# A router chain ahead of shared-expert products, a last quad of three tiles, and two waits and one addition placed differently

**Profiler page.** How to read it: one execution, slowest core, us unless ns; L and a number is a source line. 1 busy time by engine, 2 the same in 40 slices (tenths; PEclk the granted TensorE clock), 3 DMA queues, 4 the chain that set the end, 5 groups by cost and what they waited for, 6 DMA issues and landing times.

```text
span 400.2 us, 8791 instructions
## 1 busy us (share of the span) xinstructions
PE 373.9 (93%) x2646; PEld 340.0 (85%) x2647; DVE 270.2 (68%) x760; ACT 226.6 (57%) x471; POOL 223.7 (56%) x258
## 2 busy tenths in 40 slices
PE   2999999999999999998999979999999999999951
PEld 2889888898989888896878869999999999978851
DVE  4667597878878787675878734555565555524896
ACT  4863866659393847637373315667766677552210
POOL 4102415766576675756576400666766677762990
PEclk9999999999999999999999979999999999999986
DMA  8998341533507072956664757876555665366996
GB/s 268 386 288 255 146 183 56 223 122 129 216 27 292 23 290 94 401 217 237 211 227 141 233 132 221 268 230 186 167 184 168 192 187 173 110 242 251 413 406 271
DMA packets 43898, 84.72 MB, mean 212 GB/s; under 512 B 6617, under 2 KB 30814, under 8 KB 42336
## 3 DMA queue, kind: packets, MB, share of 16 engines
q1 hardware_dynamic: 36384, 66.94, 49.4%
q0 software_dynamic: 6912, 16.93, 11.4%
q10 hardware_dynamic: 576, 0.53, 0.4%
HBM read 46.06 MB, written 40.40 MB: 216 GB/s over the span
## 4 chain that ended last, share of the span: by engine, by line
PE 76%; DVE 7%; DMA 6%; issue 4%; POOL 4%; ACT 2%; SPq 1%; DVEq 0%; POOLq 0%; ACTq 0%
PE bank L1180 62%; PE bank L1405 4%; PE bank L1288 3%; PE bank L1187 3%; PE bank L1429 2%; POOL rows_by_expert L553 2%; DMA cx<-rows_by_expert 2%; DVE res_middle L1133 2%; DMA wv<-in_L_attn_Wv 1%; DMA y<-y_by_token 1%; POOL y_by_token L585 1%; DMA rows_by_expert<-xn,slot 1%; DVE res_early L1133 1%; DVE xn L945 1%; PE bank L1230 1%
## 5 line engine op out<-in xcount | busy, mean ns | idle before, releaser
L585 POOL DMA_INDIRECT y_by_token<-cy,dest x80 | 78.9, 986 | 57.4 <-ACT cy L788 30.8
L553 POOL DMA_INDIRECT rows_by_expert<-xn,slot x64 | 63.0, 985 | 21.6 <-issue 20.6
L618 ACT ACTIVATE xn<-x,shift,rstd 128x256 f32<-128x256 f32 (+1 forms) x64 | 33.2, 590 | 40.6 <-POOL shift L541 40.6
L1180 PE MATMUL bank<-we_hi,cxT_hi 128*128 x160 | 47.8, 299 | 1.3 <-DVE cxT_lo L820 1.3
L1180 PE MATMUL bank<-we_hi,cxT_lo 128*128 x160 | 46.0, 287 | 0.0
L1180 PE MATMUL bank<-we_lo,cxT_hi 128*128 x160 | 45.9, 287 | 0.0
L533 POOL TENSOR_SCALAR var_eps<-mean_var 128x4 f32<-128x4 f32 x16 | 3.8, 236 | 61.7 <-DVE mean_var L840 61.4
L1180 PE MATMUL bank<-v_hi,pT_hi 128*128 128x256 f32 x128 | 36.9, 288 | 0.0
L1180 PE MATMUL bank<-v_lo,pT_hi 128*128 128x256 f32 x128 | 36.1, 282 | 0.0
L1180 PE MATMUL bank<-v_hi,pT_lo 128*128 128x256 f32 x128 | 36.1, 282 | 0.0
L788 ACT ACTIVATE cy<-bank,gate 128x256 f32<-128x256 f32 x80 | 31.4, 475 | 6.0 <-PE bank L1180 3.5
(11 more groups left out here) (229 smaller groups left out, 1211.5 us busy)
## 6 DMA issues: line engine op xcount, KB each, us to landing
cx<-rows_by_expert SPq DMA_DIRECT2D x80, 130.0 KB
y<-y_by_token SPq DMA_DIRECT2D x16, 512.0 KB, 9.7
we_hi_dram<-we_hi_part SPq DMA_DIRECT2D x7, 768.0 KB, 3.9
x<-in_L_attn_x SPq DMA_DIRECT2D x8, 512.0 KB, 7.9
x_dram<-x SPq DMA_DIRECT2D x8, 512.0 KB, 3.2
x2T_dram<-x2T_a SPq DMA_DIRECT2D x3, 1024.0 KB
we_hi<-we_hi_dram SPq DMA_DIRECT2D x1, 3072.0 KB, 11.6
we_raw<-in_L_ffn_Wg SPq DMA_DIRECT2D x16, 128.0 KB, 3.4
```

The costliest lines, as they stand in the source:

```text
L553: g.indirect_dma_start(rows_by_expert, bass.IndirectOffsetOnAxis(ap=slot[par][:, c:c + 1], axis=0), xn2[par][:, c % NT, :], None).then_inc ...
L585: g.indirect_dma_start(y_by_token, bass.IndirectOffsetOnAxis(ap=dest[m][:, s:s + 1], axis=0), cy[m % 2][:, s, :], None, bounds_check=2 * T ...
L618: last = a.activation(dst[:, j, 0:D], src, ACT.Identity, bias=shift[k][:, j:j + 1], scale=rstd[k][:, j:j + 1])
L1180: last = t_.matmul(dst, l, r, start=(n == 0), stop=(n == 3 * len(terms) - 1))
```

**Old kernel.**

| what | before |
|---|---|
| median of 3 runs | 402.43 us (402.14 to 405.6) |
| the profiled execution | 402.35 us, its span 400.2 us |
| TensorE busy | 373.9 us (93%) |
| VectorE busy | 270.2 us (68%) |
| ScalarE busy | 226.6 us (57%) |
| GpSimd busy | 223.7 us (56%) |
| output scatters, 80 of them | 78.9 us on GpSimd, 0.986 us each |
| row scatters, 64 of them | 63.0 us on GpSimd, 0.985 us each |
| mean granted TensorE clock | 0.98 |

**Computes.**

```python
x = x + attn(layernorm(x))          # softmax((xWq)(xWk)^T) / 16 @ (xWv)
xf = layernorm(x)                   # 8 * 512 tokens of 256
shared = silu(xf @ Sg) * (xf @ Su) @ Sd          # hidden size 256
probs = softmax(xf @ Wr); topk_p, topk_i = top_k(probs, 2)
for each of the 16 experts:                      # hidden size 128
    acc += (silu(xf @ Wg) * (xf @ Wu) @ Wd) * cw[:, expert]
x = x + acc + shared
```

**Modification.**

- The last batch's logits and rank go ahead of shared-expert products on TensorE; ScalarE and VectorE follow in the same order. Part of the last batch's second normalisation goes from GpSimd to VectorE, and the low halves of the last two experts' weights are made in two pieces on GpSimd, one of them earlier.
- The last quad has three tiles on all engines, and 79 output scatters are waited for.
- Every output scatter waits for its own tile's scaled result, not for all four. In the last quad's step on TensorE the preceding quad's down products go before a product of the shared expert.
- The addition of expert results for the fourth early batch goes behind the last batch's gated products.

```diff
             sp.wait_ge(S["c_out0"], 32 * QUADS)
-            sp.wait_ge(S["c_out1"], 32 * QUADS)
+            sp.wait_ge(S["c_out1"], 32 * QUADS - 16)
...
             def scale_shift(i, k):
+                if k == 1 and isinstance(i, int) and i == B - 1:
+                    pool.wait_ge(S["xn2_ready"], i)
+                    hold(pm, 3 * i + 1)
+                    g.tensor_tensor(rstd[k][:, :], var_eps[k][:, :], minus_half[:, :], ALU.pow).then_inc(S[pm], 2)
+                    return
...
             def scatter(i, par):
-                hold("rt_slot", i + 1)
+                if isinstance(i, int) and i == B - 1:
+                    hold(f"scattered{par}", (i - par) * (8 * K * NT))
+                else:
+                    hold("rt_slot", i + 1)
...
                 hold("rt_best", 3 * i + 3)
+                if isinstance(i, int) and i == B - 1:
+                    hold("rt_slot", i + 1)
...
+            def lo_of_last_pair(h):
+                hold("we_h", B)
+                half = (LAST_PAIR.stop - LAST_PAIR.start) // 2
+                cols = slice(LAST_PAIR.start + h * half, LAST_PAIR.start + (h + 1) * half)
+                return g.tensor_tensor(we_lo[:, cols], we_raw[:, cols], we_hi[:, cols].bitcast(F32), ALU.subtract)
...
+                if not below(i, B - 1):
+                    lo_of_last_pair(0)
                 scale_shift(i, 1)
...
             batches(pool, step)
-            lo_of_experts(B - 1, we_hi[:, LAST_PAIR])
+            lo_of_last_pair(1).then_inc(S["we_l"], 1)
             scatter(B - 2, 0)
             scatter(B - 1, 1)
...
             def scatter_outputs(q, m, first=False, last=False):
-                hold("cyr", 4 * q + 4)
-                for s in range(4):
+                for s in range(3 if last else 4):
+                    hold("cyr", 4 * q + s + 1)
                     g.indirect_dma_start(y_by_token, ...
@@ ScalarE
             d_silu(1, 0)
+            logitsT(B - 1, at=0)
             d_silu(1, 1)
-            logitsT(B - 1, at=0)
+            gate_exp(B - 1)
             d_h(1)
-            gate_exp(B - 1)
@@ VectorE
             batches(dve, step)
-            d_mul(0, 0)
+            hold("mv1", B)
+            v_.tensor_scalar(var_eps[1][:, :], mean_var[1][:, :, 1], EPS, None, ALU.add).then_inc(S["pm1"], 1)
             route_rows(B - 2, at=1)
             route_b(B - 2, 0)
+            dve.wait_ge(S["pm1"], 3 * B)
+            v_.scalar_tensor_tensor(shift[1][:, :], mean_var[1][:, :, 0], -1.0, rstd[1][:, :], ALU.mult, ALU.mult)\
+                .then_inc(S["ln1"], 1)
+            d_mul(0, 0)
             d_mul(0, 1)
             x2T(B - 1, x2T_e)
             d_h(0)
             d_mul(1, 0)
+            route_a(B - 1, at=1)
             d_mul(1, 1)
-            route_a(B - 1, at=1)
-            d_h(1)
-            add_early(0)
             route_rows(B - 1, at=0)
             route_b(B - 1, 1)
             dve.wait_ge(S["rank_read"], B)
             v_.tensor_copy(row_end[0:1, :], next_row[0:1, :]).then_inc(S["row_end"], 1)
+            d_h(1)
+            add_early(0)
...
-            between = {EARLY + 2: [0], EARLY + 3: [3]}
-            behind = {EARLY + 2: [1, 2], EARLY + 3: [4]}
+            between = {EARLY + 2: [0]}
+            behind = {EARLY + 2: [1, 2], EARLY + 3: [3, 4]}
@@ TensorE
             T2(B - 1, 1)
-            d_gu(1, 1)
+            d_gu(1, 1, parts=[0])
             logitsT(B - 1, x2T_e, at=0)
+            d_gu(1, 1, parts=[1])
             pe.wait_ge(S["rank_read"], B - 1)
-            d_dn(0, between={2: lambda: logits(B - 1, at=1)})
-            d_gu(2, 0)
+            logits(B - 1, at=1)
+            d_dn(0)
             pe.wait_ge(S["logit_read"], B)
             rank(B - 1, at=0)
+            d_gu(2, 0)
             d_gu(2, 1)
...
             def c_step(q, m, first=False, last=False):
-                c_gu(q)
+                tiles = 3 if last else 4
+                c_gu(q, tiles)
                 if not last:
                     c_t(q + 1, (m + 1) % 2)
-                else:
-                    d_gu(EARLY, 0, parts=[0])
                 if not first:
                     c_dn(q - 1)
-                c_ht(q)
+                if last:
+                    d_gu(EARLY, 0, parts=[0])
+                c_ht(q, tiles)
...
             d_gu(EARLY, 0, parts=[1])
-            c_dn(QUADS - 1)
+            c_dn(QUADS - 1, 3)
```

More of the change, by code:

```diff
@@ L767, in c_x, with c_silu, c_h, c_y @@
                     hi(cxT_hi[:, 4 * h:4 * h + 4, :].rearrange("p k t -> p (k t)"), bank[h][:, :], "cxh")
-            def c_silu(q):
+            def c_silu(q, last=False):
                 for h in range(2):
+                    n = 1 if last and h else 2
                     act.wait_ge(S["cgu"], 2 * q + h + 1)
-                    a.activation(csilu[:, 2 * h:2 * h + 2, :],
-                                 bank[2 + h][:, :].rearrange("p (s c f) -> p s c f", s=2, c=2)[:, :, 0, :],
+                    a.activation(csilu[:, 2 * h:2 * h + n, :],
+                                 bank[2 + h][:, :].rearrange("p (s c f) -> p s c f", s=2, c=2)[:, 0:n, 0, :],
                                  ACT.Silu).then_inc(S["cs"], 1)
-            def c_h(q):
+            def c_h(q, tiles=4):
                 act.wait_ge(S["cth"], q + 1)
-                hi(chT_hi[:, :, :].rearrange("p s t -> p (s t)"), bank[4][:, :], "chh")
-            def c_y(q, m):
+                hi(chT_hi[:, 0:tiles, :].rearrange("p s t -> p (s t)"), bank[4][:, 0:tiles * P], "chh")
+            def c_y(q, m, tiles=4):
                 if at_least(q, 2):
@@ L784, in c_y @@
                 act.wait_ge(S["cgate"], q + 1)
-                for s in range(4):
+                for s in range(tiles):
                     if s % 2 == 0:
@@ L791, in c_step @@
             def c_step(q, m, first=False, last=False):
-                c_silu(q)
+                c_silu(q, last)
                 if not last:
@@ L796, in c_step @@
                     c_y(q - 1, (m - 1) % 4)
-                c_h(q)
+                c_h(q, 3 if last else 4)
             c_x(0)
@@ L801, in _ @@
             d_silu(EARLY, 0)
-            c_y(QUADS - 1, (QUADS - 1) % 4)
+            c_y(QUADS - 1, (QUADS - 1) % 4, 3)
             d_silu(EARLY, 1)
@@ L1082, in c_x, with c_mul, c_h @@
                        cxT_hi[:, 4 * h:4 * h + 4, :].rearrange("p k t -> p (k t)"), "cxl")
-            def c_mul(q):
+            def c_mul(q, last=False):
                 for h in range(2):
+                    n = 1 if last and h else 2
                     dve.wait_ge(S["cs"], 2 * q + h + 1)
-                    v_.tensor_tensor(ch[:, 2 * h:2 * h + 2, :], csilu[:, 2 * h:2 * h + 2, :],
-                                     bank[2 + h][:, :].rearrange("p (s c f) -> p s c f", s=2, c=2)[:, :, 1, :],
+                    v_.tensor_tensor(ch[:, 2 * h:2 * h + n, :], csilu[:, 2 * h:2 * h + n, :],
+                                     bank[2 + h][:, :].rearrange("p (s c f) -> p s c f", s=2, c=2)[:, 0:n, 1, :],
                                      ALU.mult).then_inc(S["chm"], 1)
-            def c_h(q):
+            def c_h(q, tiles=4):
                 dve.wait_ge(S["chh"], q + 1)
-                lo(chT_lo[:, :, :].rearrange("p s t -> p (s t)"), bank[4][:, :],
-                   chT_hi[:, :, :].rearrange("p s t -> p (s t)"), "chl")
+                lo(chT_lo[:, 0:tiles, :].rearrange("p s t -> p (s t)"), bank[4][:, 0:tiles * P],
+                   chT_hi[:, 0:tiles, :].rearrange("p s t -> p (s t)"), "chl")
             def c_gate(q, m):
@@ L1114, in c_step @@
             def c_step(q, m, first=False, last=False):
-                c_mul(q)
+                c_mul(q, last)
                 if not last:
                     c_x(q + 1)
-                c_h(q)
+                c_h(q, 3 if last else 4)
                 if not last:
@@ L1407, in c_t, with c_gu @@
                     last.then_inc(S["ct"], 1)
-            def c_gu(q):
+            def c_gu(q, tiles=4):
                 at = of_tiles(mybir.EngineType.PE, 1, q)
-                for s in range(4):
+                for s in range(tiles):
                     if s % 2 == 0:
@@ L1418, in c_gu, with c_ht @@
                                     for k in range(DK)])
-                    if s % 2:
+                    if s % 2 or s == tiles - 1:
                         last.then_inc(S["cgu"], 1)
-            def c_ht(q):
+            def c_ht(q, tiles=4):
                 if isinstance(q, int) and q == 0:
                     pe.wait_ge(S["dsum"], EARLY)
-                for s in range(4):
+                for s in range(tiles):
                     if s % 2 == 0:
@@ L1430, in c_ht, with c_dn @@
                 last.then_inc(S["cth"], 1)
-            def c_dn(q):
+            def c_dn(q, tiles=4):
                 at = of_tiles(mybir.EngineType.PE, 1, q)
@@ L1463, in _ @@
                 if b == EARLY + 1:
-                    pe.wait_ge(S["cyr"], 4 * QUADS)
+                    pe.wait_ge(S["cyr"], 4 * QUADS - 1)
```

**After the run.** The kernel now needs 0.76% less time.

The changed kernel takes 400.41 us (median of 20 runs, 397.82 to 404.04) where the kernel before takes 403.54 us (20 runs beside them, 401.5 to 405.6). The ratio is 0.9924 with a 95% interval of 0.9902 to 0.9945, so 3.1 us faster, half of the forecast 6.2 us. The profiled execution has a span of 398.3 us (before 400.2) and TensorE is busy for 370.7 us (before 373.9).

The account below looks back on a forecast made before the run. TensorE, busy 93% of the span, was taken as the bound. Terms 1.9 - 0.5 + 0.4 + 2.2 + 1.8 + 0.4 = 6.2 us took 402.4 to 396.2 us, range 392.6 to 399.6 us.

Parts of the forecast that it names:

- The earlier row scatters would take away the whole 1.9 us wait for the first gathered tiles: Start of the expert stage: TensorE's transposes no longer wait for the first gathered tiles, gaining all 1.9 us.
- the 4 us of the forecast: Before the expert stage: the last batch's eight row scatters come about 4 us earlier, an estimate.
- New short waits of TensorE would cost 0.5 us: Before the expert stage: TensorE waits for the transposed last batch and first gated product, giving back perhaps 0.5 us.
- the way to a slower kernel: GpSimd's subtraction delays VectorE's first gated product, and waits before output scatters make GpSimd pace the quads: about 406 us.
- A shorter idle time would give back 0.4 us of the slow first products: Start of the expert stage: the first 24 products, 5.22 us against 2.84 us later, recover 0.4 us of 2.4.
- The last output scatter would land about 2.5 us earlier, and 2.2 us of it reach the end: Last quad: one tile and scatter less, no wait for four copies; loads of y follow earlier, gaining 2.2 us.
- The moved addition would fill idle time of VectorE and give 1.8 us, and the last products, run faster, 0.4 us: Tail: a 2.71 us addition moves behind the last gated product, gaining 1.8 us, plus 0.4 us from 24 faster products.
- The risk that a wait before each output scatter makes GpSimd the pace: Expert stage quads: the waits stretch the 1.29 us scatter spacing until GpSimd, not TensorE, paces; part of the 406 us case.

Follow-up runs that it names:

- the router's part alone: The kernel before with only the last batch's new chain order on all engines, the split GpSimd subtraction and the split second normalisation: 402.04 us, ratio 0.9956.

**Why the prediction was wrong.**

The forecast was 396.2 us (392.6 to 399.6); the time is 400.41 us. The direction was right, the size twice too large. The main cause of the measured gain is the part at the end of the expert stage: with the three-tile last quad, the wait per output scatter and the down products moved ahead, and nothing else of the change, the kernel took 401.25 us where the kernel before took 404.07 us, ratio 0.9910 (0.9879 to 0.9941).

- **The earlier row scatters would take away the whole 1.9 us wait for the first gathered tiles.** This step failed. The scatters' issue did end earlier, by 2.0 us and not the 4 us of the forecast, and they had landed 1.6 us earlier. But the gather has another wait right behind theirs, for the shared-expert down products of the third early batch. In the kernel before these were done at 229.0 us, only 0.5 us before the scatters landed at 229.5 us, so earlier scatters alone could win little more than that. In the changed kernel they are done at 229.9 us, because TensorE stood still for 1.14 us ahead of them (next step); in a kernel where it did not, they were done at 228.6 us. The profile after shows SyncE 2.1 us in that wait and TensorE 1.6 us without tiles. With that one wait taken out of the changed kernel it took 396.89 us against 400.23 us beside it. The wait stood in the code before the change; the forecast took only the one that ended last in the old trace.
- **New short waits of TensorE would cost 0.5 us.** Mis-sized: 1.14 us. The shift of the last normalisation, moved to VectorE, took 1.81 us beside GpSimd's half subtraction, and the first gated product now stands behind it. With the subtraction moved behind the scatter of the last batch but one (and the gather's wait for the down products taken away) the same shift took 0.16 us and TensorE's wait was gone. The forecast named this collision only as the way to a slower kernel. The trace before showed its like: a VectorE product of 128x4 took 3.29 us beside GpSimd's undivided subtraction of 3.55 us, and there no product of TensorE waited for it. The expert stage thus began 0.6 us later instead of 1.4 us earlier.
- **A shorter idle time would give back 0.4 us of the slow first products.** The trace gave 0.6 us there (5.22 to 4.62 us). But with the router's part alone the kernel was 1.8 us faster (ratio 0.9956) although its expert stage began no earlier, with a mean granted clock of 0.9855 against 0.980 over all executions, and at about the same clock it was not faster (402.06 us at 0.984 to 0.986, where the kernel before took 401.44 us at 0.984 and 0.985). That the clock is the cause is argued from these means and not shown by a run that changes the clock alone, and what raised the clock stays open. The changed kernel has the higher clock too (0.986 in the median of its 20 executions), which would explain that the later start of its expert stage did not make it slower.
- **The last output scatter would land about 2.5 us earlier, and 2.2 us of it reach the end.** Held: in the kernel that has this part alone about 3.0 us reach the loads of y in its one profile, and 2.0 us the first sum, since the loads took 1.0 us longer there; the medians are 2.8 us apart, and the ratio gives 3.6 us (1.2 us to either side of it). In the changed kernel's profile it is 2.8 us less than before from the last but one quad's hidden-layer transposes to the first sum.
- **The moved addition would fill idle time of VectorE and give 1.8 us, and the last products, run faster, 0.4 us.** This step failed. VectorE has no such idle time. From the first addition of y to the end it stands still for about 0.5 us in the kernel before (0.45 us, waiting for the last down products), because an addition that begins while GpSimd sums y takes 2.6 to 3.4 us there, against 1.2 us once GpSimd is done. The idle time that the forecast read was TensorE's. TensorE's idle time fell from 4.4 to 1.8 us, and with the addition moved alone the kernel took 403.53 us against 404.07 us, ratio 0.9982 (0.9955 to 1.0008), so about 0.7 us, not clear of zero, and the 2.2 us that were counted lie outside the interval. The last products were not faster either: their group's mean is 336 ns after and 332 ns before.
- **The risk that a wait before each output scatter makes GpSimd the pace** did not come true: the scatters still follow each other every 1.29 us.

Taken together: of the counted 1.9 us at the front only 0.3 us of waiting went and 1.14 us came in its place, of the 2.2 us in the tail about 0.7 us came, the end of the expert stage gave what was counted, and 3.1 us are left. How the parts add is not settled: alone they give 0.9910, 0.9982 and 0.9956, together 0.985, where the whole was measured at 0.9924 (0.9902 to 0.9945) and a second time at 0.9886 (0.9848 to 0.9924).

**What to carry to other kernels.**

An earlier producer moves a transfer only up to the next wait in the transfer's own queue: read all the waits ahead of it in the code, with the times at which each would end after the reordering, above all where the reordering delays one of them. Here the next wait had ended only 0.5 us before the one that the old trace shows. An idle time of one engine is worth something only if the engine that ends last has room; ask of a moved instruction whether its own engine is idle in the place where it goes. Before a small operation is moved from GpSimd to VectorE, look at what GpSimd does in that moment, and whether an engine waits for what stands behind the operation.

**What the runs showed of the hardware.**

**VectorE beside GpSimd.** A VectorE operation on two small SBUF operands (128x4) took 1.81 us while a GpSimd subtraction of 1.83 us ran, and 0.16 us when it did not. Additions of 128x1024 from SBUF took 3.24 and 3.43 us beside GpSimd's sums and 1.21 us after them. The waiting goes both ways: a GpSimd sum took 2.40 us alone, but up to 3.4 us where a VectorE addition had begun before it, as here in the kernel before, where the addition was 0.13 us ahead and kept its 1.23 us:

```profile
371.94 1.23 DVE L1133 TENSOR_TENSOR res_early<-res_early,y 128x1024 f32<-128x1024 f32 x1 [1.49 <-POOL y L594]
```

```profile
372.07 3.37 POOL L594 TENSOR_TENSOR y<-y,y 128x1024 f32<-128x1024 f32 x1 [0.16 <-DMA y<-y_by_token]
```

In these rows the one that starts second takes longer by about what is left of the first. VectorE operations with one operand in PSUM kept their 0.67 to 0.70 us beside GpSimd. The Trainium skill, "GPSIMD Engine Reference", section "Specifications", says that GpSimd shares its SBUF interfaces with VectorE and contends with VectorE instructions that have two SBUF inputs; the traces agree.

**The granted clock after a short idle time.** At the start of the expert stage TensorE stood for 1.88 us and again for 0.71 us in the kernel before, and for 1.57 and 1.12 us in the changed one. The granted clock fell to 0.50, the lower of its two levels (1.2 GHz for 2.4 GHz), for a part of the 8 us from 234 us on (mean 0.57 and 0.79). In the kernel before it fell behind the first of the two waits, which ended at 234.01 us: it reads 1.00 until 234.2 us and 0.50 from 234.4 to 241.1 us; in the changed kernel it read 1.00 until 237.2 us and fell behind both. In another execution of the changed kernel, with 1.46 and 1.12 us, it did not fall there at all. Over the executions the times spread with it: 397.15 us at a mean clock of 0.989 and 402.14 us at 0.980, for one and the same program. The Trainium skill, "TensorE: Matmul & The Clock Gate", section "What's actually happening", tells of the same two levels, and of a slow phase at a kernel's start that takes in a different number of matmuls from run to run. The traces agree on the levels, and here it is the slow phases in the middle of the kernel that differ between executions of one program. For whoever times such a kernel it means that a gain of 0.5% needs many executions, and that one profile may show either case.
